# An order change in a three-stage audio tower: VectorE's conv taps, two ScalarE copies and TensorE's router steps

## What was changed

Four orders change. VectorE waits for `c`'s second inverse deviation (`until_rstd_r`) before it goes on with the conv taps of `x_`, and `choose` moves behind the spectrum and its statistics. ScalarE copies both halves of `xnT` ahead of the first relu, and `x2T` behind the sine copy. TensorE transposes `x2` behind the sine transform, runs the router behind the cosine transform, and transposes k ahead of the rank. Nine idle products (`keep_clock(9)`) are added ahead of the very first channel transform.

```diff
@@ ScalarE, run
                 do(x_, keep_xT, 1, 0, p)
-                do(a_, relu, 0)
                 do(b, keep_xnT, 0)
                 do(b, keep_xnT, 1)
+                do(a_, relu, 0)
                 do(a_, relu, 1)
                 do(c, norm_o)
...
                 do(b, keep_v, 1)
-                do(c, keep_x2T, 0)
-                do(c, keep_x2T, 1)
                 do(b, keep_v, 2)
                 do(b, keep_k, 0)
                 do(a_, keep_sine)
+                do(c, keep_x2T, 0)
+                do(c, keep_x2T, 1)
@@ VectorE
+            def until_rstd_r(c):
+                dve.wait_ge(crstd_sb.sem, crstd_sb.count(c, 1))
...
                 do(c, stats_r)
                 do(a_, pool_pairs, 1)
+                do(c, until_rstd_r)
                 do(x_, tap, 0, 3, p)
...
                 do(x_, tap, 1, 3, p)
-                do(c, choose)
                 if first(a_):
                     dve.wait_ge(in_a.sem, in_a.count(0))
                 do(a_, spectrum)
                 do(a_, stats_y)
+                do(c, choose)
                 do(b, decay_chunk, 0)
                 do(c, place)
@@ TensorE, run
                 if first(a_):
                     pe.wait_ge(in_a.sem, in_a.count(0))
+                    keep_clock(9)
                 do(a_, dft_channels, 0)
...
+                do(a_, dft_sine)
                 do(c, transpose_x2, 0)
                 do(c, transpose_x2, 1)
-                do(a_, dft_sine)
+                do(a_, dft_cosine)
                 do(c, router)
-                do(a_, dft_cosine)
...
                 do(b, score, 0)
...
+                do(b, transpose_k)
                 do(c, rank)
-                do(b, transpose_k)
                 do(b, score, 1)
```

## The computation

```python
# x: (8, 750, 192)
h = depthwise_conv(x, w_dw, K=7) + b_dw              # per channel, SAME
h = relu(pointwise(h, w_pw) + b_pw)                  # 192 x 192
h = max over pairs of positions                      # 375 positions
y = real(fft2(h))                                    # over positions and channels
h = layernorm(y) * gamma + beta

x1 = layernorm(h)                                    # attention with decay
q, k, v = silu(x1 @ Wq), silu(x1 @ Wk), silu(x1 @ Wv)       # 12 heads of 16
out = causal (q k^T * exp(log_slope * distance)) v
out = (out * sigmoid(x1 @ Wg1 @ Wg2)) @ Wo
h = h + layernorm(out) * ln_w + ln_b

x2 = layernorm(h)                                    # mixture of 8 experts, top 2
logits = x2 @ Wg + bg
h = h + sum over the two experts of gate_e * (relu(x2 @ W1e + b1e) @ W2e + b2e)
```

## Baseline

| what | value |
|---|---|
| time, median of three runs | 704.89 us (703.11 to 708.97) |
| the profiled execution's own time | 709.42 us |
| its span | 707.6 us |
| TensorE busy (matmuls) | 621.6 us, 88% |
| VectorE busy | 357.2 us, 50% |
| ScalarE busy | 281.4 us, 40% |
| GpSimd busy | 266.6 us, 38% |
| GpSimd's power, line 616 | 32 times, 49.7 us together |
| mean granted TensorE clock | 0.934 of full speed |

### One profiled run, no edit

The page is one execution under the profiler, slowest core; times in us unless marked ns, Lnnn a source line. Parts: engine busy times, 40 slices in busy tenths (PEclk is TensorE's granted clock), DMA queues, the critical chain, the costliest instruction groups (busy, mean ns, idle before and its releaser), DMA issues.

```text
span 707.6 us, 15547 instructions
## 1 busy us (share of the span) xinstructions
PE 621.6 (88%) x4631; PEld 511.8 (72%) x4632; DVE 357.2 (50%) x1259; ACT 281.4 (40%) x683; POOL 266.6 (38%) x340
## 2 busy tenths in 40 slices
PE   2897899897889889888988978999999999999991
PEld 1694657566576566575755877999999999999981
DVE  3434575876746758667455341344434443444340
ACT  2244436163441442633424112554455445544440
POOL 2002323653633437534262422333333333333331
PEclk9959999999976999999999969999999999999996
DMA  3411053111120011001010764232333333323324
GB/s 95 134 48 35 28 240 85 43 24 33 43 50 18 27 49 44 16 9 37 17 46 17 203 169 104 48 46 47 52 52 45 48 51 52 45 48 51 53 30 141
DMA packets 44990, 42.86 MB, mean 61 GB/s; under 512 B 15693, under 2 KB 41765, under 8 KB 44780
## 3 DMA queue, kind: packets, MB, share of 16 engines
q1 hardware_dynamic: 29436, 25.29, 13.0%
q0 software_dynamic: 14160, 16.53, 12.5%
q10 hardware_dynamic: 1360, 0.60, 0.4%
HBM read 27.24 MB, written 17.42 MB: 63 GB/s over the span
## 4 chain that ended last, share of the span: by engine, by line
PE 67%; POOL 8%; issue 7%; DVE 7%; ACT 5%; DMA 2%; SPq 2%; POOLq 0%; ACTq 0%; DVEq 0%
PE ps L1716 15%; PE ps L1699 10%; PE ps L1704 7%; PE ps L1433 6%; PE ps L1474 6%; POOL rstd L616 4%; PE ps L1537 4%; PE ps L1500 4%; PE ps L1401 2%; PE ps L1732 2%; POOL routed L642 2%; PE ps L1571 1%; PE ps L1405 1%; ACT o_ln L830 1%; PE ps L1533 1%
## 5 line engine op out<-in xcount | busy, mean ns | idle before, releaser
L1716 PE MATMUL ps<-w,wide 128*128 x648 | 116.7, 330 | 3.9 <-issue 1.9
L947 ACT ACTIVATE area<-store 128x1158 f32 x54 | 63.2, 1170 | 123.1 <-DVE wide L1334 122.2
L1716 PEld LDWEIGHTS ps<-w,wide 128*128 128x128 f32 x648 | 103.9, 190 | 9.7 <-issue 9.6
L684 POOL DMA_INDIRECT total<-wide,dest x54 | 84.2, 1560 | 24.8 <-issue 13.0
L1699 PE MATMUL ps<-wide,area 128*128 128x128 f32 x648 | 82.4, 278 | 0.0
L613 POOL TENSOR_TENSOR minus<-fill,mv 125x3 f32<-125x3 f32 x32 | 11.5, 361 | 184.5 <-DVE mv L1010 184.3
L1699 PEld LDWEIGHTS ps<-wide,area 128*128 128x128 f32 x648 | 80.5, 194 | 0.1
L368 POOL TENSOR_TENSOR idle<-idle 1x1 f32<-1x1 f32 x62 | 11.3, 183 | 168.5 <-DVE wide L1351 138.9
L1351 DVE SCALAR_TENSOR_TENSOR wide<-ps,gate_of,x_area 128x192 f32<-128x192 f32 x54 | 22.6, 418 | 103.1 <-PE ps L1716 103.1
L1334 DVE TENSOR_SCALAR wide<-ps,area 128x128 f32<-128x128 f32 x162 | 46.9, 345 | 39.4 <-issue 35.4
L642 POOL DMA_INDIRECT routed<-x,slots x48 | 59.1, 1232 | 17.4 <-issue 17.4
(11 more groups left out here) (184 smaller groups left out, 1065.5 us busy)
## 6 DMA issues: line engine op xcount, KB each, us to landing
x_area<-routed SPq DMA_DIRECT2D x54, 129.5 KB, 2.1
w<-in_w POOLq DMA_DIRECT2D x1, 4608.0 KB, 14.4
store<-in_w SPq DMA_DIRECT2D x8, 384.0 KB
x_area<-in_x SPq DMA_DIRECT2D x7, 375.0 KB
total<-resid SPq DMA_DIRECT2D x8, 281.2 KB
out_rows<-total SPq DMA_DIRECT2D x1, 2250.0 KB, 9.0
store<-in_w SPq DMA_DIRECT2D x16, 96.0 KB
x_area<-in_x SPq DMA_DIRECT2D x14, 72.0 KB
```

What stands on the lines that cost most here:

```text
L684: nc.gpsimd.indirect_dma_start(total, bass.IndirectOffsetOnAxis(ap=dest[p][:, 0:1], axis=0), yo[p][:, :], None, compute_op=ALU.add).then_i ...
L947: nc.scalar.activation(w1[p], store[:, ds(e, 1), :].rearrange("p o w -> p (o w)"), ACT.Copy).then_inc(w1_sb.sem, 1)
L1716: last = mm(ps[6 + p][:, 0:D], hid[p][:, m, :], w2[:, ds(e, 1), m, :].rearrange("p o d -> p (o d)"), start=(m == 0), stop=(m == FC - 1))
```

## On the chip

Run time went down by 3.3%.

Medians of four runs each, taken side by side: 706.93 us before, 681.89 us after. The ratio is 0.9672, 95% interval 0.9589 to 0.9756: 3.3% faster, 23 us of 706.93 us (17 to 29).

The account below looks back on a forecast made before the run. The prediction took TensorE to set the pace in full turns: about 2.9 us saved in each of five turns, 14.5 us, plus about 1 us in each of two, gave 16 us, to 689 us, range 682 to 697.

Parts of the forecast that it names:

- VectorE's wait: GpSimd's power, 4.97 us ahead of the transpose of x2, should fall near 0.9 us, with x2 about 4 us earlier.
- The stops: TensorE's stops ahead of the queries and the transpose of x2: about 2.9 us in each of five turns, 14.5 us.
- a stop of about 2.2 us ahead of the transpose of `x2`: TensorE's 2.17 us stop, with GpSimd's long power behind it, was to shrink once VectorE waits and x2 comes earlier.
- one of about 1 us ahead of the queries: TensorE's 1.04 and 1.13 us waits for ScalarE's xnT copy: nearly all gone with the copies ahead of the relu.
- about five long powers: On GpSimd, the 49.7 us of all 32 powers leave room for about five long ones, one per turn with c and x_.
- The costs: On VectorE, taps about 2 us later fit 6.91 us idle before choose; choose, 1.96 us, just fits ahead of the scores' decay.
- Swapping rank and the transpose of k: On TensorE, exchanging these two was counted as zero.
- the clock was counted as nothing: The sum for the turns held only shortened TensorE stops, with no term for matmul time at another clock.
- sum of 16 us: 14.5 us from five turns plus about 1 us in each of two turns with the xnT copy alone.
- the nine idle products as zero: The idle products added ahead of the first channel transform were counted as worth zero.
- the sine transform following directly: On TensorE, the sine transform follows the values almost directly; ScalarE's 3.45 us wait ahead of the chan copies mostly goes.

## Afterwards

### Why the prediction had the cause right and the size too small

**The main cause: VectorE's wait.** With the whole change the kernel takes 681.9 us; with the wait alone taken out of it, 713.9 us; with the wait alone put into the kernel before, 0.9665 of the time before (0.975 by the median of all five executions), where the whole change gives 0.9672. The taps on VectorE ran at the same time as GpSimd's short chain for the inverse deviation, and held one instruction of that chain up until the run of taps was over. The power beside two of the five taps of one turn, from the timeline of the kernel before:

```profile
294.14 4.97 POOL L616 TENSOR_TENSOR rstd<-vp,half_neg 125x3 f32<-125x3 f32 x1
...
294.55 0.99 DVE L1069 SCALAR_TENSOR_TENSOR wide<-xT,w_dw,wide 128x750 f32<-128x750 f32 x1
...
297.41 0.99 DVE L1069 SCALAR_TENSOR_TENSOR wide<-xT,w_dw,wide 128x750 f32<-128x750 f32 x1
```

The last tap ends at 298.40 and the power at 299.11, 0.71 us later, close to the 0.85 us that a power takes undisturbed. With the wait out of the changed kernel the subtraction two instructions earlier is held instead, 4.18 us against a median of 0.20, and the power is 0.85 us. So it is no matter of the power: the instruction that meets the taps pays. The Trainium skill, "SBUF — State Buffer", section "Who interferes with whom", says that a VectorE instruction with two SBUF inputs contends with a GpSimd instruction that reads SBUF; a tap has two (the shifted row and the running sum), and the trace agrees. The Trainium skill, "SBUF — State Buffer", section "SBUF: two separate sides", says that whichever of the two starts first gets the shared ports for its whole instruction and the other blocks; by the records above the power began 0.41 us before the first tap and was held all the same, so the order of the records does not show who is served, and the measured 4.97 us decides. The runs show that the taps hold the chain; that it is these ports is the Trainium skill's account.

**The stops: right in place, and in size but for one turn.** The prediction took 14.5 us off five turns, for a stop of about 2.2 us ahead of the transpose of `x2` and one of about 1 us ahead of the queries in each, and counted about five long powers, one in each. In the trace before four of the five turns are so, with powers of 4.80 to 4.97 us and stops of 2.17 to 2.29 us. In the first, from 82 us, the power took 2.15 us, the shift behind it 2.06 us, and the stop was 1.06 us. Measured, the time without a matmul in those turns fell by 13.8 us, and a turn at equal clock by 3.1 us against 2.9 predicted. The stop ahead of the queries by itself, brought back by putting the first relu ahead of the `xnT` copies again, cost 0.7 to 1.4 us a turn at equal clock.

**The costs: right.** `choose` and the later taps were said to fit into idle time of VectorE. In the fifth of these turns of the changed kernel VectorE still waits 0.31 us for the scores after `choose`, and 1.75 us for the cosine transform after the last tap. Swapping rank and the transpose of k was counted as zero: the stop of 0.67 us ahead of the second scores became one of 0.73 to 0.82 us ahead of the transpose of k.

**The step that failed: the clock was counted as nothing.** The prediction's sum of 16 us took only stops of TensorE, and the nine idle products as zero. Measured are 23 us. Two terms were mis-sized. The larger one is the matmuls of the five turns, which cost 199.0 us before and 189.5 us after in the profiled executions, though as many: 9.5 us that the sum did not have. With the wait alone put into the kernel before they cost 189.4 us, with the nine products alone 201.7 us, so this term goes with the wait. The rows tie it to the stops: with the wait alone taken out, 18 products of the sine transform behind a stop of 3.62 us took 4.09 us at a granted clock of 0.50, where in the changed kernel, without a stop, they took 2.20 us at 1.00. Those are the two levels of 1.2 and 2.4 GHz. The smaller term is the nine products: put alone into the kernel before they are worth 0.4% (0.9956, 0.9923 to 0.9988). Taken out of the changed kernel the ratio goes from 0.967 to 0.974, but these intervals overlap. The first sine and cosine transforms take 4.17 us in every trace with the products, and 7.88 us in two of the three without them. The Trainium skill, "TensorE: Matmul & The Clock Gate", section "What's actually happening", says that the clock is gated by how busy the engine has recently been; the trace agrees, with granted clocks of 0.86 to 0.93 in the turns with the long stop against 0.92 to 1.00 in the changed kernel.

**What the range missed is narrow, what stays open is not.** The median, 681.89 us, lies 0.11 us below a range of 682 to 697 us. How the 7 us between 16 and 23 divide is not settled: executions of the changed kernel lie up to 8.5 us apart (680.53 to 689.05 us), those with the wait alone 18 us (683.41 to 701.51 us), the clock of a single turn differs from one turn to the next, and the effects of the parts taken alone add up to more than the whole, within their intervals.

**Sold as a package, most of the package was idle.** The five moves, of the transpose of `x2`, the router, the rank, the `x2T` copies and `choose`, brought nothing measurable (0.9657 with them put back, 0.9672 with them). Without the wait they do harm: with all the rest kept the kernel took 1.0076 of the time before. The sine transform, now first, needs ScalarE's copies of the channel transform's result, which stand behind the late normalisation on ScalarE, so the stop grows from 2.2 to 3.6 us. About 0.8 us of that, an estimate from the starts of the rows in one turn of each, is TensorE coming earlier because the stop ahead of the queries is gone; that stop has only moved. The prediction had leaned on the sine transform following directly; it does, but the old order does as well once `x2` is early.

**A small give-back that was not foreseen.** In the turn without `x_` TensorE now waits longer for `xn`, the normalised input of the attention. That turn with the change, and its stop, in the windows and the timeline of the changed kernel:

```profile
278.76:320.17 41.41, 36.90 (x272) 26.45 (x273) 22.88 (x86) 16.06 (x37) 17.99 (x27) 0.96 0.10 26
```

```profile
291.71 1.38 POOL L642 DMA_INDIRECT routed<-x,slots  x1 [0.30 <-issue]
...
293.54 1.43 POOL L616 TENSOR_TENSOR rstd<-vp,half_neg 125x3 f32<-125x3 f32 x1
...
297.08 0.68 PE L1448 MATMUL ps<-ident,xn 125*96 125x125 f32 x3 [2.35 <-ACT xn L830]
```

The same turn took 40.60 us before, and the stop was 0.26 us. GpSimd issues six scatters before it makes the next inverse deviation, and its power and shift, 0.89 and 0.20 us there before, took 1.43 and 0.52 us beside the taps. The stop is not tied to that turn: the changed kernel also has one of 0.97 us in the full turn from 196.95 us, and with the orders put back there is one of 1.19 us in a full turn and none in the turn without `x_`. Why it comes in some turns and not in others is not settled.

### What to carry to other kernels

When a tiny instruction on GpSimd shows one duration in most places and five times that in some, look at what VectorE runs beside it; holding VectorE back for 1.0 to 1.5 us freed a chain here that TensorE waited for. Price a stop of TensorE above its length: here five stops of 3.6 to 3.9 us came with 14.7 us more in the same matmuls at the lower clock. Take a bundled change apart: one line carried most of this one, and the reordering that seemed to be its centre does harm without that line.

### What the runs showed of the hardware that was not expected

A run of five taps back to back held a GpSimd instruction for the whole run, 4.18 to 4.97 us, not for the length of one tap (0.99 us), in four of five turns before and in all five with the wait alone taken out of the changed kernel. In the first turn before it was otherwise: the power, begun 0.38 us before the first tap, was done after 2.15 us, and the shift behind it was held for 2.06 us, to the end of the run. The other way round the hold is short: in the changed kernel the first tap, issued 0.16 us after GpSimd's q_dec (1.15 us long), took 1.79 us instead of 0.99 us. A stop of about 2.2 us was followed by the lower clock in some turns and not in others: in the kernel before the sine transform's 18 products took 3.94 us after the stop at 204.96 us and 2.13 us after the equal stop at 301.08 us. One more profile, of the kernel before with the nine products added and these stops in place, shows the third and fourth of the five turns struck alike, the second in it alone: 2.10, 3.61, 3.94, 3.05 and 2.13 us, against 2.10, 2.12, 3.94, 3.06 and 2.13 us before. What decides it is open.
